# Third products of 64 rows, side by side, in the attention scores and the graph-convolution tiles of an eight-core GNN kernel

## The edit

In the scores, K's remainder gets a tile of its own (`KL`), and Q's high part and remainder share one (`QHL`): high over remainder in the first half of the nodes, remainder over high in the second. `KH` with `QHL` then gives two of the products in one matmul of 128 rows; K's remainder meets Q's high part in a matmul of 64 rows, in rows 0 to 63 for one half and in rows 64 to 127 for the other, each into its own PSUM bank. The product of the two remainders is left out. In the graph tiles the matmul with the remainder of the third weight likewise takes 64 rows, other rows for each half, and `R2` carries the factor 2 that the doubled rows gave before.

```diff
-        KHL = rounded("KHL", 1, [P, N])
-        QH = rounded("QH", 2, [P, N])
-        QL = rounded("QL", 10, [P, N])
+        KH = rounded("KH", 1, [P, N])
+        KL = rounded("KL", 10, [P, N])
+        QHL = rounded("QHL", 2, [P, N])
...
                     for h in range(2):
                         if i == 0:
                             pe.wait_ge(q_out, h + 1)
-                        pe.matmul(s_banks(i)[:, h, :], KHL[:, tile(i)], QH[:, half(h)], start=True, stop=False)
-                        ins = pe.matmul(s_banks(i)[:, h, :], KHL[:, tile(i)], QL[:, half(h)], start=False, stop=True)
+                        pe.matmul(s_banks(i)[:, h, :], KH[:, tile(i)], QHL[:, half(h)], start=True, stop=False)
+                    for h in range(2):
+                        r = slice(F * h, F * h + F)
+                        ins = pe.matmul(s_banks(i)[:, h, :], KL[r, tile(i)], QHL[r, half(h)], start=False, stop=True)
                     ins.then_inc(s1_ready, 1)
...
                     for h in range(2):
-                        ins = pe.matmul(y_bank(t, h), R2[:, tile(t)], WL[:, 2, half(h)], start=False, stop=True, skip_group_check=True)
+                        r = slice(F * h, F * h + F)
+                        ins = pe.matmul(y_bank(t, h), R2[r, tile(t)], WL[r, 2, half(h)], start=False, stop=True, skip_group_check=True)
                     ins.then_inc(y_ready, 1)
...
-                    act.activation(KHL[:, half(h)], PS[:, K_BANK[h], :], ACT.Identity, bias=wt(W_BK, 1)).then_inc(k_high, 1)
+                    act.activation(KH[:, half(h)], PS[:, K_BANK[h], :], ACT.Identity, bias=wt(W_BK, 1)).then_inc(k_high, 1)
...
-                    act.activation(QH[:, half(h)], PS[:, 4 + h, :], ACT.Identity, bias=wt(W_BQ, 1)).then_inc(q_high, 1)
+                    act.activation(QHL[:, half(h)], PS[:, 4 + h, :], ACT.Identity, bias=wt(W_BQ, 1)).then_inc(q_high, 1)
...
-                    act.activation(R2[:, half(h)], PS[:, 7 if h else 2, :], ACT.Copy).then_inc(r2_high, 1)
+                    act.activation(R2[:, half(h)], PS[:, 7 if h else 2, :], ACT.Copy, scale=2.0).then_inc(r2_high, 1)
...
-                    dve.scalar_tensor_tensor(KHL[F:P, half(h)], PS[F:P, K_BANK[h], :], WT[F:P, W_BK:W_BK + 1], bits(KHL[F:P, half(h)]),
+                    dve.scalar_tensor_tensor(KL[:, half(h)], PS[:, K_BANK[h], :], wt(W_BK, 1), bits(KH[:, half(h)]),
                                              ALU.add, ALU.subtract).then_inc(k_out, 1)
...
-                    dve.scalar_tensor_tensor(QL[:, half(h)], PS[:, 4 + h, :], wt(W_BQ, 1), bits(QH[:, half(h)]),
+                    r = slice(0, F) if h else slice(F, P)
+                    dve.scalar_tensor_tensor(QHL[r, half(h)], PS[r, 4 + h, :], WT[r, W_BQ:W_BQ + 1], bits(QHL[r, half(h)]),
                                              ALU.add, ALU.subtract).then_inc(q_out, 1)
```

## The computation

```python
# second layer
Q = x @ Wq + bq
K = x @ Wk + bk
V = x @ Wv
score = softmax(einsum('bnc,bmc->bnm', Q, K), axis=1)
out   = relu(einsum('bnm,bmc->bnc', einsum('bnm,mc->bnc', score, adj), V))
# third layer, 3 graph powers, D = 16 embedding columns
A_stack = [I, A, 2 A A - I]
x_g = einsum('knm,bmc->bnkc', A_stack, x)
w   = einsum('nd,dkio->nkio', embedding, weight)
out = einsum('bnki,nkio->bno', x_g, w) + b
```

## Where the time went without the edit

| | before |
|---|---|
| time, median of 3 runs | 164.18 us (159.26 to 165.08) |
| the profiled execution | 159.71 us, span of its slowest core 157.9 us |
| TensorE matmul busy | 142.1 us (90%) |
| VectorE / ScalarE busy | 104.9 us (66%) / 80.9 us (51%) |
| granted TensorE clock, cores | 0.986 to 0.994 |

### One profiled run, no edit

How to read it: one execution, slowest core, us unless ns; L and a number is a source line. 1 busy time by engine, 2 the same in 40 slices (tenths; PEclk the granted TensorE clock), 3 DMA queues, 4 the chain that set the end, 5 groups by cost and what they waited for, 6 DMA issues and landing times.

```text
span 157.9 us, 2298 instructions; the slowest of 8 cores (155.5 to 157.9 us)
## 1 busy us (share of the span) xinstructions
PE 142.1 (90%) x782; PEld 105.7 (67%) x782; DVE 104.9 (66%) x274; ACT 80.9 (51%) x188; POOL 39.7 (25%) x52
## 2 busy tenths in 40 slices
PE   6998799989999979989999988999989999979940
PEld 5675594878876658767754416688868889758830
DVE  0058967999797865964898536825734878972183
ACT  3016598577754425626779734424447876023102
POOL 0032700505435560000049770030000752000000
PEclk9999999999999999999999999999999999999997
DMA  5999982000000009100000000000000000000001
GB/s 80 190 207 390 369 313 79 0 4 0 0 2 0 10 0 346 57 2 0 0 0 4 0 0 0 0 4 0 0 4 2 2 0 0 0 2 4 0 0 66
DMA packets 2880, 8.44 MB, mean 53 GB/s; under 512 B 352, under 2 KB 736, under 8 KB 2864
## 3 DMA queue, kind: packets, MB, share of 16 engines
q1 hardware_dynamic: 2576, 7.81, 16.1%
q10 hardware_dynamic: 288, 0.43, 1.3%
HBM read 7.97 MB, written 0.26 MB: 52 GB/s over the span
## 4 chain that ended last, share of the span: by engine, by line
PE 56%; DVE 21%; DMA 11%; ACT 4%; issue 3%; POOL 1%; SPq 1%; DVEq 0%
PE PS L416 12%; PE PS L812 6%; DMA arena<-in_l_weights 6%; DMA HNAT<-in_h_nat 5%; PE PS L535 4%; PE PS L724 3%; PE PS L713 3%; PE PS L616 3%; PE PS L600 3%; PE PS L551 3%; PE PS L816 2%; PE PS L714 2%; PE PS L819 2%; PE PS L532 2%; PE PS L842 2%
## 5 line engine op out<-in xcount | busy, mean ns | idle before, releaser
L474 PE MATMUL PS<-ADJH,ONR 128*128 128x512 f32 x59 | 18.1, 428 | 0.2 <-DVE LN_V L295 0.2
L1058 ACT ACTIVATE arena<-PS,WT 128x64 f32<-128x64 f32 x56 | 12.3, 333 | 5.1 <-PE PS L819 5.1
L474 PEld LDWEIGHTS PS<-ADJH,ONR 128*128 128x128 f32 x59 | 10.3, 188 | 4.1 <-issue 1.3
L1387 DVE TENSOR_REDUCE NMX<-PS 128x1 f32<-128x1024 f32 x8 | 9.8, 1221 | 2.7 <-PE PS L714 2.7
L1104 POOL TENSOR_TENSOR arena<-arena,CC 128x512 f32<-128x512 f32 x8 | 8.3, 1042 | 12.4 <-DVE arena L1257 12.4
L1015 ACT ACTIVATE arena<-PS,NMX 128x1024 f32<-128x1024 f32 x8 | 8.9, 1114 | 3.6 <-DVE NMX L1387 3.6
L535 PE MATMUL PS<-TG,OH 128*128 128x128 f32 x72 | 10.1, 262 | 0.0
L535 PEld LDWEIGHTS PS<-TG,OH 128*128 128x128 f32 x72 | 9.6, 190 | 0.0
L478 PE MATMUL PS<-TSB 128*128 128x512 f32 x23 | 8.2, 508 | 1.3 <-DVE TSB L1164 1.3
L1155 POOL TENSOR_TENSOR arena<-arena 128x128 f32<-128x128 f32 (+1 forms) x10 | 3.9, 390 | 21.7 <-DVE arena L1455 21.3
L551 PE MATMUL PS<-XWHL,ADJH 128*128 128x130 f32 x63 | 8.6, 279 | 0.7 <-ACT ADJH L891 0.7
(11 more groups left out here) (270 smaller groups left out, 335.9 us busy)
## 6 DMA issues: line engine op xcount, KB each, us to landing
RAW<-in_adj_tr SPq DMA_DIRECT2D x8, 512.0 KB, 13.9
arena<-in_l_weights SPq DMA_DIRECT2D x1, 1536.0 KB, 9.2
arena<-in_h_tr SPq DMA_DIRECT2D x2, 256.0 KB, 8.8
WT<-in_weights SPq DMA_DIRECT2D x1, 386.0 KB, 10.4
CN<-in_consts ACTq DMA_DIRECT2D x1, 257.0 KB, 6.8
arena<-in_x_tr SPq DMA_DIRECT2D x1, 256.0 KB, 6.0
HNAT<-in_h_nat SPq DMA_DIRECT2D x1, 256.0 KB, 8.5
XN<-in_x_nat SPq DMA_DIRECT2D x1, 256.0 KB, 17.9
```

The source lines that it names most:

```text
L474: pe.matmul(PS[:, bank, :], ONR[:, :], ADJH[:, 0, 0:HALF], start=True, stop=True)
L1058: ins = act.activation(PR[t][:, HALF + d * F:HALF + (d + 1) * F], PS[:, YPAIR[t % len(YPAIR)][1], d * F:(d + 1) * F], ACT.Copy, scale=wt(W ...
L1387: dve.tensor_reduce(NMX[:, i:i + 1], s_banks(i), AX.XY, ALU.max, negate=True).then_inc(max_ready, 1)
```

## Timing with the edit

New time over old: 1.0158, so slower.

| | after |
|---|---|
| time, median of 4 runs | 162.02 us (161.6 to 162.32) |
| ratio to before | 1.0158, 95% interval 1.0121 to 1.0195 |
| the profiled execution | 161.6 us, span of its slowest core 159.8 us |
| granted TensorE clock, cores | 0.984 to 0.993 |

The kernel became 1.6% slower, about 2.5 us. Two of the four runs of the kernel before (164.18 and 165.08 us) fell in a slower state of the chip, so the ratio is to the other two, 159.26 and 159.52 us, or 159.4 us in the mean.

What follows compares the result with a forecast made beforehand. The prediction took TensorE to bound both stages: 3.6 us saved by pairs against 4.2 us for 28 switches leaves +0.6 us on 159.7. It forecast no change within 2%, 160.6 us, from 157.4 to 164.2.

Steps and rivals of the forecast that it cites:

- TensorE bounds both stages, so its gains and costs reach the end: Scores and graph tiles: the chain of waits runs unbroken through TensorE's matmuls, so its savings or costs pass to the end.
- The row halves overlap and save about 0.23 us on each of 16 pairs, 3.6 us in all: Scores and graph tiles: paired matmuls run side by side in about half of 0.45 us, saving 3.6 us in all.
- The change adds 28 changes of shape, 16 in the graph tiles and 12 in the scores: Two switches per graph tile; in the scores, two more for four tiles and one more for the other four.
- A change of shape costs 0.15 us, so the sum comes out near nothing: Both stages: 28 switches at 0.15 us cost 4.2 us against 3.6 us saved, leaving +0.6 us.
- The 0.33 us that the prediction read there: Going from full to 64-column matmuls, the next weight load starts 0.33 us after the last matmul instead of under it.
- 0.2 us a change as a possibility: Both stages: the alternative switch cost, at which the 28 switches leave +2 us.
- VectorE and ScalarE do the same operations of the same length, so nothing else moves: Outside TensorE: both engines were to do the same number of operations of the same length.
- The way to a clear loss, halves that do not overlap, at 163.9 us: Both stages: row halves do not overlap, 28 switches add 4.2 us to 159.7; slower by over 2% had chance 0.15.

## Review

### Why the prediction was right in its parts and wrong in its sum

The change lets 16 pairs of TensorE matmuls, eight in the scores and eight in the graph tiles, run side by side in 64 rows each. The kernel became 1.6% slower (ratio 1.0158, interval 1.0121 to 1.0195). The main cause: each change of the array between 128-row and 64-row matmuls costs 0.21 us, 0.43 us for going there and back, and this is more than the 0.23 us that a pair saves. With four-column 64-row pairs added to the old kernel's graph tiles alone, a tile took 0.43 us more and the kernel 163.64 us in place of 159.4.

- **TensorE bounds both stages, so its gains and costs reach the end: right, but for the first score tile (below).** The chain of waits runs through it after the change too; the 2.4 us that the eight traces show in the two stages and their tail come out at the end as 2.5.
- **The row halves overlap and save about 0.23 us on each of 16 pairs, 3.6 us in all: right.** The two weight loads of a pair lie in 0.18 us together, and with both products forced into the same rows a pair took 0.66 in place of 0.43 us, and the kernel 165.25 us. The Trainium skill's page TensorEngine Tiling (Array Packing), section Tiling Modes, states that different tiles can load weights and multiply in parallel; the traces agree.
- **The change adds 28 changes of shape, 16 in the graph tiles and 12 in the scores: borne out.** Score tiles that have full matmuls behind them lost 0.16 us; those with the 64-column weighted sum behind them, which had a change of shape there already, gained 0.03 us.
- **A change of shape costs 0.15 us, so the sum comes out near nothing: this step failed.** A change costs 0.21 us. A graph tile (third layer) took 2.47 us after the change; eight full matmuls and one for the pair, at 0.227 us each (six took 1.36 us), leave 2.47 - 9 x 0.227 = 0.43 us for two changes. At 0.15 us, 28 changes less the 3.6 us saved give +0.6 us; at 0.21 us they give +2.3, and with the 0.3 us of the next point 2.6, against 2.5 measured. The 0.15 us were the mean of the two changes around one weighted sum, 0.10 us on the way into its 64-column shape and 0.20 us on the way back. The way back had the right size; the way in was the low one, and ahead of the 64-row pair it measured 0.43 - 0.23 = 0.20 us. Why the way into the weighted sum shows only 0.10 us stays open. The gap of the load queue did not tell them apart: it was 0.36 us ahead of the weighted sum and 0.35 us ahead of the pair. (The 0.33 us that the prediction read there count from the start of the last full matmul, and not from its end; the trace puts that one gap down to GpSimd, but another weighted sum has the same 0.36 us with nothing to wait for.) The prediction named 0.2 us a change as a possibility, with +2 us, but took the lower figure and called the outcome no change. Its 160.6 us were also 0.3 us above its own sum, 159.7 + 0.6 = 160.3, without a term for them; that this lies nearer to the 162.02 us measured is luck.
- **VectorE and ScalarE do the same operations of the same length, so nothing else moves: nearly.** Their busy times over the whole span are the same, but an order and one length were overlooked. In the first score tile the full matmul with the second half of Q must now come before the 64-row pair, and that half is written last. The timeline of TensorE there, before (idle time before a matmul in brackets, with its releaser):

```profile
75.74 0.47 PE L713 MATMUL PS<-QH,KHL 128*128 128x512 f32 x1 [0.18 <-DVE QL L1376]
76.04 0.40 PE L714 MATMUL PS<-QL,KHL 128*128 128x512 f32 x1
76.30 0.50 PE L713 MATMUL PS<-QH,KHL 128*128 128x512 f32 x1
```

and after:

```profile
75.40 0.47 PE L714 MATMUL PS<-QHL,KH 128*128 128x512 f32 x1 [0.16 <-DVE QHL L1382]
76.09 0.49 PE L714 MATMUL PS<-QHL,KH 128*128 128x512 f32 x1 [0.21 <-DVE QHL L1382]
76.51 0.49 PE L718 MATMUL PS<-QHL,KL 64*128 64x512 f32 x2
```

  Before, another matmul stood between the two halves of Q and filled part of the wait; after, nothing does. From the first score matmul to the next work of TensorE, the product that gives V, the chains have 77.04 - 75.74 = 1.30 us before and 77.01 - 75.40 = 1.61 after. Of these 0.31 us, 0.18 lie behind the arrival of the second half (77.04 - 76.30 = 0.74 before, 77.01 - 76.09 = 0.92 after), where a full matmul and the pair now stand in place of two full matmuls. The other 0.13 lie ahead of it: VectorE's two writes of Q took 0.12 us longer. Before and after, in its timeline:

```profile
74.84 1.41 DVE L1376 SCALAR_TENSOR_TENSOR QL<-PS,WT,QH 128x512 fp32r<-128x512 f32 x2
...
74.50 1.53 DVE L1382 SCALAR_TENSOR_TENSOR QHL<-PS,WT,QHL 64x512 fp32r<-64x512 f32 x2
```

  These 0.3 us are the rest of the scores' 0.8: the pairs and their changes of shape come to 4 x 0.16 - 4 x 0.03 = 0.5. This share is read from the traces and was not tried by itself, and why the two writes took longer is not shown.
- **The way to a clear loss, halves that do not overlap, at 163.9 us.** It did not happen. The kernel that was made so took 165.25 us, 1.4 us more than that; 28 changes at 0.21 in place of 0.15 us make 1.7 us.

What makes the change of shape dear: the load queue stands for 0.35 us before the first 64-row load and for 0.25 us before the first full load behind the pair, where between full matmuls the next load runs under the matmul ahead. The Trainium skill's page TensorEngine Tiling (Array Packing), section Tiling Modes, says that changing the tiling mode, not just the tile, drains TensorE; the trace agrees, with the gap of 0.35 us beside it. How the 0.43 us divide between that and the load is not shown.

### What to carry to other kernels

Side-by-side 64-row matmuls save one matmul's stream (0.23 us at 512 columns) per pair, and an excursion to that shape among 128-row matmuls costs 0.43 us. One pair per excursion therefore lost here, and two together broke even (4.52 us for two tiles, as before). By these numbers three or more should gain, which no run here tried. Otherwise put them next to a stretch that changes shape already, where the pair cost one change and came out about even (-0.03 us a tile). Ask also which operand each reordered product waits for: a matmul that filled a wait is missed when it moves behind it.

### What the runs showed of the hardware

The way into the 64-row shape and back costs the same whether the pair streams 512 columns or 4: a tile paid 0.43 us for it in both cases, and the load queue's gap ahead of the 64-row load was 0.35 us in both. Two pairs one behind the other in the 64-row shape need no further gap: the four loads took 0.30 us, and the second pair 0.23 us.
